# The remainder of ln and of B kept in PSUM, ln straight after e, the square on ScalarE, z and h3 in the other bank

## The diff under test

The logarithm goes to the delta bank in PSUM and the first remainder operation writes there; the remainder of B is subtracted in place in its bank, so the buffer resid goes. Ln, the copy 1 + e and, from GpSimd to ScalarE, the square of e move from slot 8 (7 for the square) to the end of slot 5's decays; the remainder operations move from slot 9 to 6, delta and u from 10 to 8. z is always in bank 1, h3 too; the delta bank is free once the second remainder operation is done, the bc bank once the last part of B is. No function is new.

```diff
@@ -115,7 +115,6 @@
         shift = [sb(f"shift{k}", [P, 2 if k == 0 else 1, NT]) for k in range(4)]
         xn1 = sb("xn1", [P, T])
         xnT = [sb(f"xnT{k}", [P, KC - 1 + T], FP32R) for k in range(2)]
-        resid = sb("resid", [BCP, T])
         mid32 = sb("mid32", [BCP, T])
         crow = mid32[0:2 * NS, :]
         midp = mid32[:, :].bitcast(BF16)[:, 0:T]
@@ -291,11 +290,7 @@
 
         CONV_AT = (14, 14, 14, 15, 15, 16, 16, 16)
         FFN_AT = (12, 12, 13, 13)
-        BANK = dict(t1=0, conv=0, bc=0, delta=0, z=0, h3=0, t3=1, router=1, out=1, t2=1, h0=1, h1=1, h2=1, ffn=1)
-
-        def z_bank(st):
-
-            return slot_in(st, BANK["z"], 1 - BANK["z"])
+        BANK = dict(t1=0, conv=0, bc=0, delta=0, z=1, h3=1, t3=1, router=1, out=1, t2=1, h0=1, h1=1, h2=1, ffn=1)
 
         def experts_at(slots, n, st):
 
@@ -310,16 +305,13 @@
 
 
             turns = [("t3", (1,), EXPERT, 1, x3T_done, 1, 1), ("out", (2,), MIDDLE, 1, x1_done, 1, 1),
-                     ("delta", (3,), FRONT, 0, delta_read, 1, 1), ("router", (4,), EXPERT, 1, rlog_done, 1, 1),
-                     ("z", (5,), FRONT, 0, zs_done, 1, 1), ("t2", (6,), MIDDLE, 1, x2T_done, 1, 1),
-                     ("bc", (7,), FRONT, 0, resid_done, 1, 1), ("h0", (7,), MIDDLE, 1, hid_done, HF, 1),
+                     ("delta", (3,), FRONT, 0, glim_done, 1, 1), ("router", (4,), EXPERT, 1, rlog_done, 1, 1),
+                     ("z", (5,), FRONT, 1, zs_done, 1, 1), ("t2", (6,), MIDDLE, 1, x2T_done, 1, 1),
+                     ("bc", (7,), FRONT, 0, bc_done, 2, 2), ("h0", (7,), MIDDLE, 1, hid_done, HF, 1),
                      ("h1", (8,), MIDDLE, 1, hid_done, HF, 2), ("h2", (9,), MIDDLE, 1, hid_done, HF, 3),
-                     ("h3", (10,), MIDDLE, 0, hid_done, HF, 4), ("ffn", FFN_AT, MIDDLE, 1, res_done, 1, 1),
+                     ("h3", (10,), MIDDLE, 1, hid_done, HF, 4), ("ffn", FFN_AT, MIDDLE, 1, res_done, 1, 1),
                      ("t1", (12,), NORMS, 0, xnfull_done, 1, 1), ("conv", CONV_AT, NORMS, 0, xc_done, 1, 1)]
             assert [(t[0], t[3]) for t in turns if t[3] != BANK[t[0]]] == []
-
-            def bank_of(st, k):
-                return z_bank(st) if turns[k][0] == "z" else turns[k][3]
 
             def wait_bank(i, k):
 
@@ -330,7 +322,7 @@
                         return
                     _, _, stage, _, read, per, nth = turns[j % len(turns)]
                     b = stages(r)[stage]
-                    if bank_of(stages(r), j % len(turns)) == bank_of(stages(i), k) and b is not None:
+                    if turns[j % len(turns)][3] == turns[k][3] and b is not None:
                         pe.wait_ge(read, b * per + nth)
                         return
 
@@ -345,7 +337,7 @@
             pe.wait_ge(deltaw_done, 1)
 
             def product(st, name, b, part):
-                pg = pG[z_bank(st) if name == "z" else BANK[name]]
+                pg = pG[BANK[name]]
                 if name == "router":
                     pe.wait_ge(x3T_done, b + 1)
                     if b == 0:
@@ -568,7 +560,7 @@
                         act.wait_ge(z_mm, front + 1)
                         if front >= 2:
                             act.wait_ge(yg_done, front - 1)
-                        nc.scalar.activation(of(zs, front), wide(pG[z_bank(st)], front), ACT.Silu).then_inc(zs_done, 1)
+                        nc.scalar.activation(of(zs, front), wide(pG[BANK["z"]], front), ACT.Silu).then_inc(zs_done, 1)
                     if front is not None and n == 7:
                         act.wait_ge(bc_mm, front + 1)
                         if front >= 1:
@@ -590,12 +582,6 @@
                     if front is not None and n == 4:
                         act.wait_ge(delta_read, front + 1)
                         nc.scalar.activation(wide(expd, front), wide(expd, front), ACT.Exp, scale=-1.0).then_inc(expd_done, 1)
-                    if front is not None and n == slot_in(st, 8, 4):
-                        act.wait_ge(expd_done, front + 1)
-                        nc.scalar.activation(wide(lnd, front), wide(expd, front), ACT.Ln, bias=1.0).then_inc(lnd_done, 1)
-                        if front >= 2:
-                            act.wait_ge(u_done, front - 1)
-                        nc.scalar.activation(of(delta, front), wide(expd, front), ACT.Copy, bias=1.0).then_inc(onepd_done, 1)
                     if expert is not None and n == 5:
                         act.wait_ge(rlog_done, expert + 1)
                         nc.scalar.activation(rexp[:, 0:blocks(expert), :], rlog[:, 0:blocks(expert), :], ACT.Exp).then_inc(rexp_done, 1)
@@ -607,6 +593,15 @@
                         b, m = state_at(st, m)
                         if b is not None:
                             decay(b, m)
+                    if front is not None and n == slot_in(st, 5, 4):
+                        act.wait_ge(expd_done, front + 1)
+                        nc.scalar.activation(wide(pG[BANK["delta"]], front), wide(expd, front), ACT.Ln, bias=1.0).then_inc(lnd_done, 1)
+                        if front >= 2:
+                            act.wait_ge(u_done, front - 1)
+                        nc.scalar.activation(of(delta, front), wide(expd, front), ACT.Copy, bias=1.0).then_inc(onepd_done, 1)
+                        if front >= 2:
+                            act.wait_ge(scan_done, (front - 1) * NS)
+                        nc.scalar.activation(of(u, front), wide(expd, front), ACT.Square).then_inc(limit_done, 1)
                     for b, e in experts_at(SILU_AT, n, st):
                         for f in range(FE):
                             act.wait_ge(ehid_mm, b * NE * FE + e * FE + f + 1)
@@ -625,8 +620,8 @@
                                              bias=vec[:, V_FB + k:V_FB + k + 1]).then_inc(hid_done, 1)
                     if front is not None and n == 10:
                         act.wait_ge(resid_done, front + 1)
-                        nc.scalar.activation(wide(midp, front)[64:96, :], wide(resid, front)[64:96, :], ACT.Copy).then_inc(midp_done, 1)
-                        nc.scalar.activation(of(bc, front)[32:64, :], wide(resid, front)[32:64, :], ACT.Copy).then_inc(bc_done, 1)
+                        nc.scalar.activation(wide(midp, front)[64:96, :], pG[BANK["bc"]][64:96, 0:length(front)], ACT.Copy).then_inc(midp_done, 1)
+                        nc.scalar.activation(of(bc, front)[32:64, :], pG[BANK["bc"]][32:64, 0:length(front)], ACT.Copy).then_inc(bc_done, 1)
                     for m in DECAYS_AFTER.get(n, ()):
                         b, m = state_at(st, m)
                         if b is not None:
@@ -786,8 +781,8 @@
                     if n == 8 and front is not None:
                         dve.wait_ge(crow_done, front + 1)
                         dve.wait_ge(bchi_done, front + 1)
-                        nc.vector.tensor_tensor(wide(resid, front), pG[BANK["bc"]][0:BCP, 0:length(front)], of(bc, front),
-                                                ALU.subtract).then_inc(resid_done, 1)
+                        resid = pG[BANK["bc"]][0:BCP, 0:length(front)]
+                        nc.vector.tensor_tensor(resid, resid, of(bc, front), ALU.subtract).then_inc(resid_done, 1)
                     for b, e in experts_at(WEIGH_AT, n, st):
                         if e not in ACT_WEIGHS:
                             weigh(b, e)
@@ -812,16 +807,17 @@
                             router_head(expert)
                     if n == 11 and front is not None:
                         dve.wait_ge(midp_done, front + 1)
-                        nc.vector.tensor_tensor(of(bc, front)[64:96, :], wide(resid, front)[64:96, :], wide(midp, front)[64:96, :],
+                        nc.vector.tensor_tensor(of(bc, front)[64:96, :], pG[BANK["bc"]][64:96, 0:length(front)], wide(midp, front)[64:96, :],
                                                 ALU.subtract).then_inc(bc_done, 1)
-                    if n == slot_in(st, 9, 5) and front is not None:
+                    if n == slot_in(st, 6, 5) and front is not None:
+                        g = wide(pG[BANK["delta"]], front)
                         dve.wait_ge(onepd_done, front + 1)
                         dve.wait_ge(lnd_done, front + 1)
-                        nc.vector.scalar_tensor_tensor(out=wide(lnd, front), in0=of(delta, front), scalar=-1.0, in1=wide(lnd, front),
+                        nc.vector.scalar_tensor_tensor(out=g, in0=of(delta, front), scalar=-1.0, in1=g,
                                                        op0=ALU.add, op1=ALU.subtract).then_inc(g_done, 1)
                         dve.wait_ge(g_done, front + 1)
                         dve.wait_ge(limit_done, front + 1)
-                        nc.vector.scalar_tensor_tensor(out=wide(lnd, front), in0=wide(lnd, front), scalar=0.0, in1=of(u, front),
+                        nc.vector.scalar_tensor_tensor(out=wide(lnd, front), in0=g, scalar=0.0, in1=of(u, front),
```

(5 more changed lines are left out.)

## What the kernel has to compute

```python
def _mamba(x, ...):
    xin, z = jnp.split(jnp.einsum('btd,ed->bte', x, in_proj_w), 2, axis=-1)
    xc = jax.nn.silu(causal_conv(xin) + conv_b)          # 8 taps
    dt, Bmat, Cmat = split(jnp.einsum('btd,ed->bte', xc, x_proj_w))   # 8, 16, 16
    delta = jax.nn.softplus(jnp.einsum('btr,dr->btd', dt, dt_proj_w) + dt_proj_b)
    dA = jnp.exp(delta[..., None] * A)                   # 16 states
    dBx = delta[..., None] * Bmat[:, :, None, :] * xc[..., None]
    # h = h * dA_t + dBx_t;  y = sum over states of h * C_t
    y = (ys + xc * D_param) * jax.nn.silu(z)
    return jnp.einsum('btd,ed->bte', y, out_proj_w)

h = _layernorm(x)
r = h + _mamba(_layernorm(h, ln1_g, ln1_b), ...)
x = x + r + relu(_layernorm(r, ln2_g, ln2_b) @ w1.T + b1) @ w2.T + b2
g = _layernorm(x)
x = x + sum_e cw[t, e] * (silu(g @ w1[e]) @ w2[e])       # top 2 of 8 by softmax
```

## Where the time went without the edit

| | |
|---|---|
| Median of 3 runs | 556.86 us |
| Profiled execution, its own time | 556.06 us |
| Its span, first to last instruction | 554.3 us |
| Granted TensorE clock, mean | 0.910 |
| Busy: TensorE / VectorE / ScalarE / GpSimd | 432.5 / 423.7 / 410.3 / 405.4 us |
| Chain that ended last: GpSimd, issue, TensorE, VectorE | 52%, 21%, 9%, 8% |

### Its profile

One profiled execution on the slowest core, in us unless ns is written; L12 is line 12 of the kernel. 1 busy time (PEld: TensorE's weight loads), 2 busy tenths in 40 slices (PEclk: granted clock), 3 DMA queues, 4 the chain that ended last, 5 costly groups with the idle time before them and its releaser, 6 DMA issues.

```text
span 554.3 us, 7914 instructions
## 1 busy us (share of the span) xinstructions
PE 432.5 (78%) x2465; PEld 335.4 (61%) x2465; DVE 423.7 (76%) x745; ACT 410.3 (74%) x788; POOL 405.4 (73%) x445
## 2 busy tenths in 40 slices
PE   1726445657579988989889988977897998998986
PEld 0414124225356876677757775866676786887876
DVE  2067988987977799797989799979998887855420
ACT  4498862868199867986798859885977878975663
POOL 3354984788487978796898688878987797786433
PEclk9957557689689999998999989999999999999999
DMA  7661167046504560345215530554154134231000
GB/s 210 201 263 44 31 176 247 4 96 162 200 1 89 142 229 2 78 124 189 88 41 143 170 126 8 147 158 165 22 134 135 37 79 115 76 57 22 20 11 11
DMA packets 20411, 58.89 MB, mean 106 GB/s; under 512 B 2033, under 2 KB 13345, under 8 KB 14737
## 3 DMA queue, kind: packets, MB, share of 16 engines
q1 hardware_dynamic: 16240, 41.60, 21.6%
q0 software_dynamic: 4128, 16.78, 15.2%
HBM read 39.24 MB, written 2.36 MB: 75 GB/s over the span
## 4 chain that ended last, share of the span: by engine, by line
POOL 52%; issue 21%; PE 9%; DVE 8%; DMA 6%; ACT 3%; SPq 1%; POOLq 0%; DVEq 0%; ACTq 0%
POOL hC L894 23%; POOL xs L882 11%; DMA hC<-hC 5%; POOL rstd L872 4%; PE pO L440 3%; PE pG L380 2%; DVE hs L778 2%; POOL hC L902 2%; POOL delta L935 2%; PE pH L430 2%; POOL reld L931 2%; POOL xs L909 1%; POOL ysum L906 1%; POOL vare L869 1%; POOL xs L917 1%
## 5 line engine op out<-in xcount | busy, mean ns | idle before, releaser
L894 POOL TENSOR_TENSOR hC<-hs,hC 128x512 f32<-128x512 f32 (+1 forms) x144 | 173.9, 1233 | 51.6 <-DVE hs L778 51.3
L778 DVE TENSOR_TENSOR_SCAN hs<-dA,pBC 128x512 f32<-128x512 f32 (+1 forms) x128 | 146.0, 1141 | 0.2
L440 PEld LDWEIGHTS pO<-m2w,hm 128*128 128x128 f32 x1024 | 122.2, 192 | 13.2 <-issue 12.1
L440 PE MATMUL pO<-m2w,hm 128*128 128x128 f32 x1024 | 127.2, 276 | 2.3 <-ACT ym L519 1.9
L430 PE MATMUL pH<-x3T,m1wp 128*128 128x512 f32 (+1 forms) x432 | 116.5, 407 | 15.8 <-ACT hm L615 15.7
L882 POOL TENSOR_TENSOR xs<-xs,ym 128x512 f32<-128x512 f32 (+1 forms) x72 | 88.5, 1229 | 34.2 <-ACT ym L519 27.0
L673 DVE TENSOR_TENSOR pBC<-u,pBC 128x512 f32<-128x512 f32 (+1 forms) x144 | 89.8, 624 | 15.7 <-PE pBC L412 15.3
L430 PEld LDWEIGHTS pH<-x3T,m1wp 128*128 128x128 f32 x432 | 76.9, 198 | 36.1 <-ACT hm L615 19.5
L412 PE MATMUL pBC<-bc,sel 96*128 96x512 bf16 (+1 forms) x144 | 57.7, 402 | 47.5 <-DVE hs L778 47.4
L499 ACT ACTIVATE dA<-delta,negA 128x512 f32<-128x512 f32 (+1 forms) x144 | 84.8, 663 | 0.1
L615 ACT ACTIVATE hm<-pH 128x512 f32<-128x512 f32 (+1 forms) x144 | 71.9, 548 | 12.4 <-PE pH L430 11.5
(11 more groups left out here) (101 smaller groups left out, 692.2 us busy)
## 6 DMA issues: line engine op xcount, KB each, us to landing
hC<-crows SPq DMA_DIRECT2D x28, 1024.0 KB, 4.7
hC<-hC POOLq DMA_DIRECT2D x14, 1024.0 KB, 6.9
hC<-crows SPq DMA_DIRECT2D x8, 512.0 KB, 3.9
hC<-hC POOLq DMA_DIRECT2D x4, 512.0 KB, 5.1
out<-xs SPq DMA_DIRECT2D x7, 256.0 KB, 5.2
hid<-in_moe_w SPq DMA_DIRECT2D x1, 1024.0 KB, 6.3
m2w<-in_moe_w SPq DMA_DIRECT2D x1, 1024.0 KB, 8.3
ym<-in_conv_rows SPq DMA_DIRECT2D x1, 512.0 KB
```

The costliest lines, as they stand in the source:

```text
L440: last = nc.tensor.matmul(tok(pO, j), hm[:, (e % 2) * FE + f, j * P:(j + 1) * P], m2w[:, e, f, :], start=(f == 0), stop=(f == FE - 1))
L778: nc.vector.tensor_tensor_scan(hs[:, n % R_H, 0:length(scan)], dA[:, n, 0:length(scan)], wide(B_bank(scan, n), scan), carry[:, n:n + 1] if ...
L894: nc.gpsimd.tensor_tensor(hC[:, n, 0:length(scan)], hs[:, n % R_H, 0:length(scan)], hC[:, n, 0:length(scan)], ALU.mult).then_inc(hC_done, 1)
```

## On the chip

The edit cost 2.8% of the run time.

The time rose: 572.41 us (median of 4 runs, 571.87 to 572.70) beside 557.00 for the kernel before (median of 4 runs, 554.97 to 557.25), a ratio of 1.0282 (95% interval 1.0264 to 1.0301). The profiled execution has a span of 570.9 us at a mean granted TensorE clock of 0.883; before it was 554.3 us at 0.910.

What follows compares the result with a forecast made beforehand. It took VectorE and GpSimd together to bound the round: 2.6 + 0.7 + 1.2 - 2.5 = 2.0 us gained per round, 14 us over about 7 full rounds' worth, giving 543 us, range 528 to 557.

Steps and rivals of the forecast that it cites:

- VectorE and GpSimd together bound the round: One pipeline round, about 57 us, where the change acts: VectorE and GpSimd bind it, so their savings shorten the path.
- Gain and cost are the same in each of about 7 full rounds: Whole run: the net gain of 2.0 us per round was taken over about 7 full rounds' worth, 14 us.
- The later silu of z costs 2.5 us a round: ScalarE's silu of z, behind some 3 us of logarithm work, delays TensorE and bc; 2.5 us per round was subtracted.
- the stand of about 2 us on VectorE: VectorE, ahead of the remainder of B: it may stand about 2 us waiting for the bc product.
- its strongest way to a slower time: Later silu of z costs TensorE and VectorE 4.5 us or more a round; 564 us; slower in all 0.12.
- its likeliest case: Whole kernel: faster, at 543 us; chance of faster 0.77.
- the gain of 4.5: Savings per round before the cost: 2.6 and 0.7 us on VectorE and 1.2 us on GpSimd.
- The second remainder operation falls from 3.3 to about 0.7 us, and that of B by half: VectorE, with one operand in PSUM: 2.6 us less for ln's second remainder operation, another 0.7 us for B's.
- The long remainder operation waits until GpSimd is off SBUF: VectorE, scan state 9: the second operation's 3.32 us was read as waiting for GpSimd's multiply to end.
- One of two table loads goes: ScalarE: of the loads for ln and back to silu, 1.28 us each, one goes; with the added square, 0.67 us less.

## Looking back

### Why the prediction was wrong

The main cause of the slowdown is that TensorE, which works through its products in the order of the program, waits for ScalarE in two new ways, and the two add up; its clock falls at these stops too. Moving z, the second half of the input projection, and h3, the last of four hidden products of the feed-forward network, to the other PSUM bank alone took the kernel from 555.42 to 562.68 us (+1.28%): the transposes of x2, the feed-forward input, follow z in that bank and wait for silu of z. Moving the logarithm's group (its table load, ln, the copy and, now on ScalarE, the square) ahead of silu alone took it to 563.08 us (+1.49%): the next expert's hidden product then waits about 5 us for the silu of the expert before it. Both together, with every tile still in SBUF, gave 572.01 us beside 556.20 (+2.75%); the whole change gave +2.82%. In the bank run z and h3 were moved together. Putting z late in the changed kernel, behind h3 in the bank and its silu with it, won 0.8% back, so z's place is a good part of that half; how much of it is h3's was not measured by itself.

Point by point:

- VectorE and GpSimd together bound the round, so what they save the path gains. This step failed. VectorE's busy time fell by 25.7 us and GpSimd's by 9.7, and the time rose. Kept in SBUF in the same order and banks, the logarithm and the remainders cost VectorE 11.8 us more busy time and the kernel took the same time (+2.75% against +2.82%). Two full rounds in the middle took 56.91 and 58.35 us before, with VectorE busy 49.3 and 52.3 us, and 58.63 and 58.33 after, with VectorE busy 47.2 us in each. They took 58.07 and 58.05 us, with VectorE busy 48.4 and 48.3, when z was late, the logarithm's group stood behind silu and all tiles were in SBUF. So it is not the waits for silu alone that take the gain; what sets the full round stays open.
- Gain and cost are the same in each of about 7 full rounds. This failed too. About 12.8 of the 16.6 us by which the span grew are lost behind the start of unit 7, the first half unit, 7.8 of them behind that of unit 8. In that last stretch TensorE was busy 87% of the time before the change and VectorE 57%, so what VectorE saves has little to gain there.
- The later silu of z costs 2.5 us a round. This term of the sum was mis-sized, and it is 0.5 us more than the stand of about 2 us on VectorE that the forecast gives for it. TensorE stood 43.0 us in 7 rounds, 6.1 us each. What I had not seen is that the wait begins when TensorE has run dry: in the round shown it had stood 2.19 us for the silu of the expert before the change, and the 2.98 us of the logarithm's group and the silu of z come on top. The forecast named this very mechanism as its strongest way to a slower time, at 4.5 us or more a round and 564 us; it put its likeliest case on the wrong side of it. By its own sum 4.5 us only eat the gain of 4.5, and 564 us take 5.5 us a round.
- The clock was left out of the sum. Behind the stop TensorE works at half speed: from 284 to 287 us the granted clock is 0.50, the lower of its two levels of 1.2 and 2.4 GHz, and the expert's hidden product takes 2.91 us, where before, at a granted clock of 1.00 and after a stop of 2.19 us, it took 1.67. That is 1.2 us more in a round for this product alone. From the start of unit 7 to the end the same 1060 matmuls kept TensorE busy 7.8 us longer, at granted clocks of 0.91 and 0.96 in place of 1.00, and its idle time grew by 5.0 us: there the low clock cost more than the standing. The windows of the kernel before, behind its shorter stop, and of the kernel after, behind the stop and later (us, then busy us of each engine, granted clock, DMA share and GB/s):

```profile
278.00:283.00 5.00, 5.00 (x26) 3.49 (x27) 3.95 (x5) 5.00 (x14) 5.00 (x5) 1.00 0.01 2
```

```profile
284.00:287.00 3.00, 3.00 (x9) 2.56 (x10) 0.00 (x0) 1.85 (x6) 0.53 (x1) 0.50 0.00 0
289.00:294.00 5.00, 5.00 (x28) 3.44 (x27) 4.00 (x5) 3.78 (x8) 4.49 (x5) 1.00 0.37 77
```

- The second remainder operation falls from 3.3 to about 0.7 us, and that of B by half. Right: 0.69 and 0.69 us. It was not a saving of every round, though. Before, that operation took 0.69 us in three of the nine units and 2.1 to 3.35 in the other six. And its move to another slot already cut it to about 1.6 us with all operands in SBUF, so PSUM itself was worth about 0.9 us of it.
- The long remainder operation waits until GpSimd is off SBUF. The traces bear this out. Before, GpSimd had nothing running beside it in the three units where it took 0.69 us, and always something in the six where it took longer. After, with one operand in PSUM, all nine are 0.69 us or less, though GpSimd's multiply ran beside it in eight of them. This agrees with the Trainium skill, "SBUF — State Buffer", section "SBUF: two separate sides", where a VectorE operation with two SBUF inputs and a GpSimd operation that reads SBUF exclude each other for a whole instruction.
- One of two table loads goes. Right for the count in a full round; the load that stayed, 1.28 us, was moved to where TensorE waits for what follows it.

What stays open: with z late, the logarithm's group behind the silu and all tiles in SBUF the kernel takes 559.41 us, 0.4% above the kernel before (interval 0.04 to 0.76%). TensorE still waits longer in the feed-forward products, for the bank that h3 shares and for the transposed x2, and neither was taken away by itself. The PSUM tiles were not tried alone, in the old order and banks: they moved nothing beside the two waits, and with z late and the logarithm's group behind silu the kernel without them is 0.8% faster, and the product bc, which gives B and C, no longer waits in its bank for the remainder.

### What to carry to other kernels

Before moving work between slots of an engine, follow the queue of the engine that waits for what stands behind it: 3 us put ahead of one activation turned a stop of 2.2 us on TensorE into one of 5.2 to 6.25 us, and its low clock came on top. A shared PSUM bank is an order: moving a product to another bank puts its reader ahead of the next product there, so list for every bank who must have read what, and when that reader runs. Ask of each stretch by itself which engine holds it before multiplying a saving by the number of rounds: here full rounds stayed at about 58 us with 2 to 5 us less work on VectorE, and nearly half of the loss fell behind the start of the last unit, where TensorE was by far the busiest engine.

### What the runs showed of the hardware that was not expected

- TensorE's clock falls at some stops and not at all, and the length of the stop alone does not decide it. After stops of 5.2 to 6.25 us the next products ran at a granted clock of 0.50, and six of them took 2.91 to 2.93 us instead of about 1.65. After a stop of 2.19 us before the change they ran at 1.00, but after one of 2.41 us in the same execution (at 162.5 us) at 0.50 with 2.92 us, and after one of 3.10 us (in the kernel with z late, the logarithm's group behind silu and all tiles in SBUF) at 1.00.
- A VectorE operation with one PSUM operand took 0.69 us beside a busy GpSimd where the same operation with two SBUF operands took up to 3.35 (before the change, in another slot), and 0.69 beside 1.63 in the same slot and order.
- A table load took 1.28 us, and the next activation began 0.01 us behind it (278.09 + 1.28, then 279.38), with 0.02 us between the last decay and the load. The Trainium skill, "ScalarE: Activation LUTs", section "What ACT_TABLE_LOAD costs", adds a drain of about 1.38 us to each switch; the rows here show no such gap, and the measurement decides.
